# Superposition stage: magnitudes inverted by ScalarE's reciprocal root and one Newton step

**Profile.** The page is one execution under the profiler, slowest core; times in us unless marked ns, Lnnn a source line. Parts: engine busy times, 40 slices in busy tenths (PEclk is TensorE's granted clock), DMA queues, the critical chain, the costliest instruction groups (busy, mean ns, idle before and its releaser), DMA issues. The chain is left out here.

```text
span 3113.5 us, 34372 instructions
## 1 busy us (share of the span) xinstructions
PE 2796.4 (90%) x12152; PEld 2285.7 (73%) x12152; DVE 1951.3 (63%) x2603; ACT 1096.0 (35%) x1567; POOL 656.7 (21%) x648
## 2 busy tenths in 40 slices
PE   7999899999997999799999967999978777767788
PEld 6888688888886888688888856777756656656666
DVE  5477867653787666422222128989838999898254
ACT  3333553234344632222111112333433433333354
POOL 1120113021201130000000000110146666666100
PEclk9999899999999999899999988999989889988899
DMA  8974479887845696443333449999551111122431
GB/s 278 214 221 152 122 189 247 283 234 180 239 158 126 165 254 223 157 188 135 135 151 144 163 142 203 233 226 204 151 183 34 47 40 35 41 98 94 150 108 41
DMA packets 207204, 497.36 MB, mean 160 GB/s; under 512 B 20530, under 2 KB 88114, under 8 KB 193012
## 3 DMA queue, kind: packets, MB, share of 16 engines
q1 hardware_dynamic: 179040, 376.05, 38.8%
q0 software_dynamic: 20848, 71.65, 12.6%
q10 hardware_dynamic: 7204, 48.24, 3.8%
HBM read 372.15 MB, written 98.57 MB: 151 GB/s over the span
## 5 line engine op out<-in xcount | busy, mean ns | idle before, releaser
L51 PE MATMUL enc_acc<-enc_b_hi,enc_w_hi 128*128 128x512 f32 x1792 | 704.3, 393 | 47.7 <-DVE enc_w_lo L574 23.9
L52 PE MATMUL enc_acc<-enc_b_lo,enc_w_hi 128*128 128x512 f32 x1792 | 700.9, 391 | 0.0
L53 PE MATMUL enc_acc<-enc_b_hi,enc_w_lo 128*128 128x512 f32 x1792 | 700.7, 391 | 0.0
L574 DVE TENSOR_TENSOR enc_w_lo<-enc_w_raw,enc_w_hi 128x1024 fp32r<-128x1024 f32 x224 | 299.8, 1339 | 379.2 <-ACT enc_w_hi L454 379.1
L454 ACT ACTIVATE enc_w_hi<-enc_w_raw 128x1024 fp32r<-128x1024 f32 x224 | 236.7, 1058 | 600.4 <-PE enc_acc L53 486.9
L51 PEld LDWEIGHTS enc_acc<-enc_b_hi,enc_w_hi 128*128 128x128 f32 x1792 | 338.9, 189 | 122.1 <-issue 38.6
L52 PEld LDWEIGHTS enc_acc<-enc_b_lo,enc_w_hi 128*128 128x128 f32 x1792 | 339.1, 189 | 71.3 <-issue 1.0
L53 PEld LDWEIGHTS enc_acc<-enc_b_hi,enc_w_lo 128*128 128x128 f32 x1792 | 338.7, 189 | 71.0
L51 PE MATMUL sup_bank<-sup_w_hi,sup_a_hi 128*128 128x512 f32 x512 | 217.3, 424 | 116.6 <-POOL sup_a_lo L1382 95.8
L424 POOL DMA_DIRECT2D enc_w_raw<-in_w_enc x88 | 76.1, 864 | 814.5 <-DMA enc_w_raw<-in_w_enc 807.8
L856 DVE TENSOR_SCALAR proj_stage_d<-proj_acc,proj_b_col 128x512 f32<-128x512 f32 x64 | 43.6, 744 | 289.0 <-PE proj_acc L53 289.0
(11 more groups left out here) (189 smaller groups left out, 5075.0 us busy)
## 6 DMA issues: line engine op xcount, KB each, us to landing
enc_w_raw<-in_w_enc SPq DMA_DIRECT2D x296, 512.0 KB, 4.6
enc_w_raw<-in_w_enc POOLq DMA_DIRECT2D x88, 512.0 KB, 7.4
qkv<-proj_stage_d SPq DMA_DIRECT2D x32, 1024.0 KB, 3.9
attn_kk<-qkv SPq DMA_DIRECT2D x64, 512.0 KB, 17.7
enc_block<-enc_block POOLq DMA_DIRECT2D x48, 512.0 KB, 12.7
qkv<-proj_stage_a ACTq DMA_DIRECT2D x24, 1024.0 KB, 3.9
proj_s_raw<-s SPq DMA_DIRECT2D x18, 1024.0 KB, 7.6
sup_a_raw<-attn SPq DMA_DIRECT2D x68, 256.0 KB, 3.2
```

The lines of the kernel that those rows point to most:

```text
L51: nc.tensor.matmul(out, ah, bh, start=first, stop=False)
L52: nc.tensor.matmul(out, ah, bl, start=False, stop=False)
L53: return nc.tensor.matmul(out, al, bh, start=False, stop=last)
L574: nc.vector.tensor_tensor(w_lo[:, n % WS], in_slot(raw_index(g, p, i)), w_hi[:, n % WS].bitcast(F32), ALU.subtract).then_inc(w_lo_done, 1)
```

**Old kernel.**

| what | before |
| --- | --- |
| median of three runs | 3118.96 us |
| profiled execution, its span | 3115.25 us, 3113.5 us |
| busy over the span: PE, DVE, ACT, POOL | 90%, 63%, 35%, 21% |
| busy from 2480 to 2540 us (60 us of superposition): PE, DVE, ACT, POOL | 45.23, 54.40, 21.30, 38.01 us |
| granted TensorE clock in that stretch | 0.86 |
| L1588 in the whole trace (the reciprocal of magnitudes) | 32 times, 2338.8 to 2845.2 us |

**Task.**

```python
R = einsum('bnd,ned->bne', attn_r, int_Wr) - einsum('bnd,ned->bne', attn_i, int_Wi)
I = einsum('bnd,ned->bne', attn_r, int_Wi) + einsum('bnd,ned->bne', attn_i, int_Wr)
phase = arctan2(Ii * Rj - Ri * Ij, Ri * Rj + Ii * Ij)      # every pair i, j of the four states
f = cos(phase) * strength
sup_r = einsum('bijd,bjd->bd', f, R)
sup_i = einsum('bijd,bjd->bd', f, I)
norm = sqrt(sum(sup_r ** 2 + sup_i ** 2) + 1e-08)
sup_r, sup_i = sup_r / norm, sup_i / norm
```

**Patch.** The root and the reciprocal are replaced. ScalarE writes half the reciprocal root of the summed squares m2 into `g` (free between two uses), then four times its square into `part`. VectorE multiplies `part` by m2 and forms (that product - 3) times `g`, which is a Newton step with its sign turned; the sign cancels in the products of two unit vectors. New waits guard `g` and `part`, which have other users: ScalarE waits for the last use of `g` and for the subtraction that reads `part`, and the norm and the evacuation of TensorE's result wait for the Newton step (`inv_done`) before they write `part`.

```diff
@@ -1266,6 +1266,7 @@
         w_hi_done, w_lo_done, a_hi_done, a_lo_done = m.sem("w_hi_done"), m.sem("w_lo_done"), m.sem("a_hi_done"), m.sem("a_lo_done")
         mm_done, part_done, i_out, r_out = m.sem("mm_done"), m.sem("part_done"), m.sem("i_out"), m.sem("r_out")
         sq_done, m2_done, mag_done, inv_done = m.sem("sq_done"), m.sem("m2_done"), m.sem("mag_done"), m.sem("inv_done")
+        inv_begun, root_done = m.sem("inv_begun"), m.sem("root_done")
         unit_r, unit_i, cos_r_done, cos_i_done = m.sem("unit_r"), m.sem("unit_i"), m.sem("cos_r_done"), m.sem("cos_i_done")
         cos_sum, cos_done, strength_done = m.sem("cos_sum"), m.sem("cos_done"), m.sem("strength_done")
         g_begun, g_step, r_step, i_step = m.sem("g_begun"), m.sem("g_step"), m.sem("r_step"), m.sem("i_step")
@@ -1464,7 +1465,13 @@
                 nc.scalar.activation(mag[:, q % 2], ri[:, par, :, 0, cols], ACT.Square)
                 nc.scalar.activation(u[:, 1], ri[:, par, :, 1, cols], ACT.Square).then_inc(sq_done, 1)
                 act.wait_ge(m2_done, s + 1)
-                nc.scalar.activation(mag[:, q % 2], mag[:, q % 2], ACT.Sqrt).then_inc(mag_done, 1)
+                if type(c) is not int or s:
+                    act.wait_ge(r_step, s * 3 - 2)
+                    act.wait_ge(i_step, s * 3 - 2)
+                nc.scalar.activation(g[:], mag[:, q % 2], ACT.Abs_reciprocal_sqrt, scale=4.0).then_inc(root_done, 1)
+                act.wait_ge(root_done, s + 1)
+                act.wait_ge(r_out, (min(s + N, CH * N) if type(c) is int else s + N) + OUT)
+                nc.scalar.activation(part[:], g[:].rearrange("p n j -> p (n j)"), ACT.Square, scale=2.0).then_inc(mag_done, 1)
 
             def begin_g(c, q):
 
@@ -1490,6 +1497,10 @@
                 for w in range(2):
                     if w:
                         act.wait_ge(norm_sum, c * 3 + 1)
+                    elif type(c) is int:
+                        act.wait_ge(inv_done, min(c * N + 6, CH * N))
+                    else:
+                        act.wait_ge(inv_done, c * N + 6)
                     nc.scalar.activation(part[:], sup[:, w, :], ACT.Square,
                                          accum_out=norm[:, w:w + 1]).then_inc(norm_sum, 1)
                 act.wait_ge(norm_sum, c * 3 + 2)
@@ -1537,6 +1548,8 @@
                     work()
                 act.wait_ge(mm_done, c * 12 + (3 * n + 2 + MM))
                 act.wait_ge(r_out, c * 4 + (n + OUT))
+                if type(c) is not int or c:
+                    act.wait_ge(inv_done, c * N + (n - 3))
                 nc.scalar.activation(part[:], banks[n % 2 * 3 + 1][:], ACT.Copy).then_inc(part_done, 1)
                 if n:
                     imaginary_out(c, par, n)
@@ -1585,7 +1598,11 @@
 
             def magnitude(c, par, q):
                 dve.wait_ge(mag_done, c * N + (q + 1))
-                nc.vector.reciprocal(mag[:, q % 2], mag[:, q % 2]).then_inc(inv_done, 1)
+                square, m2 = part[:].rearrange("p (n j) -> p n j", n=N), mag[:, q % 2]
+                nc.vector.tensor_tensor(square, square, m2, ALU.mult).then_inc(inv_begun, 1)
+                dve.wait_ge(inv_begun, c * N + (q + 1))
+                nc.vector.scalar_tensor_tensor(out=m2, in0=square, scalar=-3.0, in1=g[:],
+                                               op0=ALU.add, op1=ALU.mult).then_inc(inv_done, 1)
 
             def quarter(c, par, q, of, meanwhile):
                 s = c * N + q
```

**After the run.** New time over old: 1.0107, so slower.

| what | before | after |
| --- | --- | --- |
| median | 3118.89 us (3118.24 to 3120.14) | 3152.45 us (3150.64 to 3154.58) |
| ratio | | 1.0107, 95% interval 1.0094 to 1.0120: slower by 1.1% |
| span of the profiled execution | 3113.5 us | 3148.8 us |
| granted TensorE clock, whole span | 0.955 | 0.95 |
| ScalarE table loads ahead of a root, in the superposition | 1 | 16, of 1283 ns each |

A forecast was written before the change was run, and what follows sets the result against it. Not VectorE's busy time but the end of GpSimd's split, which releases the cosines, and the chain from there was taken to set the pace; 3119 + 19 (pushes) + 20 (norms) = about 3158 us, between 3115 and 3185 us.

The forecast's parts named there:

- VectorE is busiest, but a cheaper inverse gains nothing: Superposition: VectorE busy 54 of 60 us, yet GpSimd's split releases the cosines, so 1.9 us less per quarter (62 us) isn't gained.
- The new instructions push GpSimd back: 24 quarters without a norm: two-input Newton instructions delay GpSimd's pair products and split, about 0.8 us each, +19 us.
- The norm behind the Newton step: First quarter of each chunk: norm waits for the Newton step over the scratch tile; 2.5 us on 8 chunks, +20 us.
- A change between two kinds of root on ScalarE: Norm's ScalarE chain: switching root kinds may add to its at least 1.55 us; no separate size given.
- ScalarE's extra square of 0.6 us has room: ScalarE, making the inverse magnitude: the added square of 0.6 us has room otherwise; nothing added to the sum.
- The other side: Rival: additions to cosines precede the split; 24 quarters gain 1.9 us each, 46 against 20 us lost, 3093 us; faster 0.14.

**Why the prediction was right.**

The prediction was 3158 us within 3115 to 3185, slower; the kernel takes 3152.45 us against 3118.89 before, 33.6 us more. Two things make it slower. In the quarters without a norm, VectorE's two Newton instructions and GpSimd's work hold each other up, GpSimd's split of the next attention tile ends later, and the cosines, which wait for the end of that split, come 0.9 us later: 19.8 us over the stage. In six of the eight quarters that take in the norm of the chunk before (the last two fall into the tail of the stage), the norm's work on ScalarE now comes after the Newton step and before the cosines: 14.3 us. With the Newton operands that ScalarE writes put into PSUM, and the norm's wait taken out, the kernel takes 3115.81 us against 3117.44 for the kernel before, no difference.

Below, a plain quarter is one that takes in no norm and makes an inverse magnitude of its own chunk; the fourth quarter of a chunk makes the first one of the next chunk.

**VectorE is busiest, but a cheaper inverse gains nothing: right, from a row that was not typical.** The prediction set the bare gain, 3.34 us for a reciprocal against 1.4 us for two instructions of 0.69 us, aside, because in one quarter of the kernel before the reciprocal had ended early and the additions behind it had stood until GpSimd's split ended. That was a fourth quarter, one in four. In a plain quarter of the kernel before, the reciprocal ended at 2515.22 us and the split at 2515.28, together, and the additions did not stand. The conclusion held all the same: the split ends no sooner when the inverse comes sooner. After the change all plain quarters look like the one that was read: the Newton step is done at 2508.88 us, the split ends at 2511.07, and the two additions take 3.16 us in place of 1.0. With the Newton operands in PSUM and the norm's wait out, plain quarters are at 15.4 us, as with the reciprocal. With GpSimd's split cut to an eighth of its columns, the kernel before keeps its 15.3 us, set by the reciprocal, and the changed kernel comes to 14.4. So in a plain quarter both had to go before anything was gained; that the split alone released the cosines was true of the fourth quarters only.

**The new instructions push GpSimd back: right, and the size too.** The reciprocal reads one tensor and ran beside GpSimd, 3.34 to 3.36 us in all 32 instances; each Newton instruction reads two tensors in SBUF, and the engines then take turns. The last pair product of GpSimd went from 0.45 to 0.90 us and the split from 2.34 to 2.78, together 0.89 us, and a plain quarter became 0.9 us longer (15.4 to 16.3). The forecast put one to two pushes of some 0.6 us into 24 quarters, 0.8 us each, 19 us; the trace shows two of 0.45 us, and 19.8 us over the 25 intervals outside the six norm quarters. With the operands that ScalarE writes moved to PSUM, and nothing else, both GpSimd instructions and the plain quarters came back to 0.45, 2.33 and 15.4 us, and the kernel to 3132.38 us. The page "SBUF — State Buffer" of the Trainium skill, in "Who interferes with whom", says that a VectorE instruction with two SBUF inputs contends with a GpSimd instruction that reads SBUF, and that one with at most one SBUF input, outside the modes that use both ports, does not. The trace agrees: 1.21 and 0.83 us with two SBUF inputs, 0.68 and 0.69 us with one.

**The norm behind the Newton step: right, with the number of quarters too high.** The norm's squares and the Newton step share a scratch tile, so the norm's ScalarE chain now stands between the Newton step and the cosines; VectorE waits 3.48 us for it. Before, the chain was hidden behind VectorE's pair products and over before the reciprocal began, not hidden behind the reciprocal as the prediction had it. The forecast took 2.5 us on 8 chunks, 20 us. With the squares sent to an idle PSUM bank, and the wait gone, a norm quarter falls from 19.0 to 16.5 us, so 2.5 us was the size, but only six quarters pay it, 15.2 us; the last two norms fall among the last splits of tiles for the dense tower's first layer, and show no cost of their own. This is the term that was mis-sized, and the sum came out 5.5 us too long. Against the kernel before, a norm quarter grew by 2.39 us (16.7 to 19.0 or 19.1), 14.3 us for six. Two things that the prediction had at nothing in these quarters nearly cancel: about 0.9 us of turns with GpSimd, and 1.1 us gained because VectorE gets to the norm's reciprocal sooner, as the 15.6 us of such a quarter shows once the operands lie in PSUM and the wait is out.

**A change between two kinds of root on ScalarE: right, and it has a price in one place only.** There are now table loads of 1.28 us ahead of the norm's root and ahead of the next reciprocal root. The first stands in the exposed chain and is 1.28 of its 3.4 us; with the norm's wait gone the load is still there, but ends at 2556.89 us, before the Newton step does at 2558.17. The page "ScalarE: Activation LUTs" of the Trainium skill, in "Table sets: the hidden batching unit", asks to batch functions by set; the alternation here is what that warns of, and the runs show that it costs only where something waits for ScalarE.

**ScalarE's extra square of 0.6 us has room: right.** It is still there when the operands lie in PSUM, and the plain quarters are back at 15.4 us.

**The other side**, that the additions come ahead of the split and the kernel takes 3093 us, did not come about: in every quarter shown GpSimd starts the split right behind its last product, and so ahead of the additions. Even with the split cut to an eighth in both kernels, the change gains 1.0 us per plain quarter and not the 1.9 us of that forecast.

**What to carry to other kernels.**

Before a costly instruction is replaced by cheaper ones, look for a place where it already ended early and see what its follower then waited for; here one such row of the kernel before told that the saving would be swallowed. Then look at the common case too: in the plain quarters two things ended together, and shortening either alone gained nothing. Count the SBUF operands of the new instructions: here two cheap ones with two SBUF tensors each made a quarter 0.9 us longer than a dear one with a single tensor, because GpSimd worked beside them. An operand that another engine has to write anyway can be written to a free PSUM bank, which took that 0.9 us back. A scratch tile that is given a second user adds a wait to the first: check whether the first was hidden, and what stands behind it.

**What the runs showed of the hardware.**

- When VectorE's instructions read two SBUF tensors, VectorE and GpSimd took turns instruction by instruction. In the quarter shown, VectorE's product got on when GpSimd's pair product at line 1295 ended, GpSimd's next one (line 1296) after VectorE's product, VectorE's second instruction after that, and GpSimd's split last; a row's duration took in the wait, on either engine (0.90 for 0.45 us on GpSimd, 1.21 for 0.68 us on VectorE).
- One of the two operands in PSUM was enough to be out of this: 0.68 and 0.69 us for the Newton instructions beside a busy GpSimd, and GpSimd's product and split back at 0.45 and 2.33 us.
- A table load on ScalarE lengthened the norm's chain by its own 1.28 us and little else: the instruction ahead of it ended at 2562.33, the load ran from 2562.35 to 2563.63, and the root began at 2563.65. The page "ScalarE: Activation LUTs" of the Trainium skill, in "What ACT_TABLE_LOAD costs", gives about 2.66 us for a switch with a drain; no drain shows in these rows, and the measurement decides.
